# Graph attention with a mixture-of-experts layer on one core: shift the attention argument by the exact head maximum, clamp it at zero, and reorder VectorE's steps of a visit

## The edit

The one value `tops` (the largest over the heads) that was added to the destination scores and subtracted from the source scores is gone: the scores are plain copies. Rounding can now leave the argument of the exponential slightly above zero, and a new VectorE step `e_clamp` (128x16, minimum with 0) limits it; ScalarE waits for it instead of `e_shift`. The new step writes part 0 of `earg`, and the counter `b_estep` goes up four times a visit. The order of VectorE's steps is changed as well: `e_add`, which waits for ScalarE's copy of the scores, stands ahead of `make_ST` and `accumulate` instead of behind them, and the four small steps alternate with `make_ST`, `accumulate` and `one_hot`. ScalarE's instruction is a copy instead of an identity with a bias.

```diff
--- before.py
+++ after.py
@@ -243,7 +243,6 @@
         visit_tile, group_free, visit_group = visit_tables[0:1, :], visit_tables[32:33, 0:GROUPS + 1], visit_tables[64:65, :]
         visit_word = sb(graph, "visit_word", [65, VISITS], I32)[64:65, :]
         level = sb(graph, "level", [P, HEADS])
-        tops = sb(graph, "tops", [P, 2])
         npass_i = sb(graph, "npass_i", [P, 1], I32)
 
         BULK = 6
@@ -604,8 +603,6 @@
                 nc.vector.scalar_tensor_tensor(out=npass_i[:, :], in0=npass_f[:, 1:2], scalar=float(PASSES_MAX - 1), in1=late[:, :],
                                                op0=ALU.min, op1=ALU.add).then_inc(a_passes, 1)
                 step(nc.vector.tensor_copy(level[:, :], spread_all[:, 0, 0:HEADS]))
-                step(nc.vector.tensor_reduce(tops[:, 0:1], spread_all[:, 0, 0:HEADS], AX.X, ALU.max))
-                step(nc.vector.tensor_scalar(tops[:, 1:2], tops[:, 0:1], -1.0, None, ALU.mult))
                 dve.wait_ge(a_raw_root, 1)
                 step(nc.vector.reciprocal(rstd[:, :], rstd[:, :]))
                 dve.wait_ge(a_late, 16 * 2)
@@ -885,7 +882,7 @@
                     sp.wait_ge(b_kept, 16 * NE)
                     for i in range(2):
                         sp.wait_ge(b_back[i], 16 * len(range(i, NE, 2)))
-                    for done, total in ((b_group, GROUPS), (b_rows, PAIRS), (b_S, VISITS), (b_ST, VISITS), (b_dest, VISITS), (b_estep, 3 * VISITS),
+                    for done, total in ((b_group, GROUPS), (b_rows, PAIRS), (b_S, VISITS), (b_ST, VISITS), (b_dest, VISITS), (b_estep, 4 * VISITS),
                                         (b_arg, VISITS), (b_turned, NE), (b_turned_out, NE), (b_conv_ps, NE), (b_conv, NE), (b_p, VISITS), (b_msg, VISITS + 1), (b_sum, VISITS), (b_acc, VISITS), (b_es, VISITS),
                                         (b_astep, A_STEPS), (b_asquare, TOP * NA), (b_ahot, TOP * NA), (b_fstep, FIN_STEPS), (b_reset, NT), (b_rden, NB), (b_scaled, NT), (b_added, NT), (b_stats, NT), (b_var, len(SPANS)),
                                         (b_root, len(SPANS)), (b_ready, len(SPANS)), (b_xn, NT), (b_xT_ps, NT), (b_xT, NT), (b_log_ps, NT), (b_log, NT),
@@ -925,7 +922,7 @@
             def _(dve):
                 step = stepper(dve, b_vstep)
 
-                step(nc.vector.tensor_scalar(nodes[:, :, 0:HEADS], esed[:, :, HEADS:SH], tops[:, 0:1], None, ALU.add))
+                step(nc.vector.tensor_copy(nodes[:, :, 0:HEADS], esed[:, :, HEADS:SH]))
                 step(nc.vector.tensor_copy(passes_left[:, 0:1], npass_i[:, :]))
                 step(nc.vector.tensor_copy(reverse[:, :], reverse_i[:, :]))
                 npass = dve.value_load(npass_i[0:1, 0:1], min_val=1, max_val=PASSES_MAX)
@@ -986,20 +983,25 @@
 
                     def e_add(v, s, r):
                         dve.wait_ge(b_es, v + 1)
-                        dve.wait_ge(b_estep, 3 * v + 1)
+                        dve.wait_ge(b_estep, 4 * v + 1)
                         nc.vector.tensor_tensor(earg[:, s % 4, 0, :].rearrange("p (g h) -> p g h", g=G),
                                                 es_edge[:, s % 4, :, :], dest_sum[:, s % 4, :, 0:HEADS], ALU.add).then_inc(b_estep, 1)
 
                     def e_lrelu(v, s, r):
-                        dve.wait_ge(b_estep, 3 * v + 2)
+                        dve.wait_ge(b_estep, 4 * v + 2)
                         nc.vector.scalar_tensor_tensor(out=earg[:, s % 4, 1, :], in0=earg[:, s % 4, 0, :], scalar=SLOPE,
                                                        in1=earg[:, s % 4, 0, :], op0=ALU.mult, op1=ALU.max).then_inc(b_estep, 1)
 
                     def e_shift(v, s, r):
-                        dve.wait_ge(b_estep, 3 * v + 3)
+                        dve.wait_ge(b_estep, 4 * v + 3)
                         nc.vector.tensor_tensor(earg[:, s % 4, 2, :].rearrange("p (g h) -> p g h", g=G),
                                                 earg[:, s % 4, 1, :].rearrange("p (g h) -> p g h", g=G),
-                                                dest_sum[:, s % 4, :, HEADS:SH], ALU.subtract).then_inc(b_arg, 1)
+                                                dest_sum[:, s % 4, :, HEADS:SH], ALU.subtract).then_inc(b_estep, 1)
+
+                    def e_clamp(v, s, r):
+
+                        dve.wait_ge(b_estep, 4 * v + 4)
+                        nc.vector.tensor_scalar(earg[:, s % 4, 0, :], earg[:, s % 4, 2, :], 0.0, None, ALU.min).then_inc(b_arg, 1)
 
                     settled = [0]
 
@@ -1223,9 +1225,9 @@
                         take_aside(v + SUMMED - 1, aside_of(s))
                         at = acc[:, bass.ds(tile, 1), :].rearrange("p o c -> p (o c)")
                         nc.vector.tensor_tensor(at, at, psM[s % 2][:, 0:ROW], ALU.add).then_inc(b_acc, 1)
-                    written_out(VISITS, SR, [(e_sum, AHEAD), (look_up, AHEAD + 1), (make_ST, 0), (accumulate, AHEAD + 1 + MSG_TO_ACC),
-                                             (e_add, AHEAD), (e_lrelu, AHEAD), (one_hot, AHEAD + 1), (e_shift, AHEAD),
-                                             (message, AHEAD + 1), (finish, None), (ahead, None)], steps=FINISH)
+                    written_out(VISITS, SR, [(e_sum, AHEAD), (look_up, AHEAD + 1), (e_add, AHEAD), (make_ST, 0), (e_lrelu, AHEAD),
+                                                       (accumulate, AHEAD + 1 + MSG_TO_ACC), (e_shift, AHEAD), (one_hot, AHEAD + 1),
+                                                       (e_clamp, AHEAD), (message, AHEAD + 1), (finish, None), (ahead, None)], steps=FINISH)
                     dve.wait_ge(b_acc, VISITS)
                     dve.wait_ge(b_fstep, FIN_STEPS)
                     dve.wait_ge(b_log, NT)
@@ -1256,16 +1258,16 @@
                         act.wait_ge(b_group, group + 1)
                         if not early(v, 4):
                             act.wait_ge(b_arg, v - 3)
-                        nc.scalar.activation(es_edge[:, s % 4, :, :], ring[:, bass.ds(slot, 1), :, D:ROW].rearrange("p o g h -> p (o g) h"),
-                                             ACT.Identity, bias=tops[:, 1:2]).then_inc(b_es, 1)
+                        nc.scalar.copy(es_edge[:, s % 4, :, :],
+                                       ring[:, bass.ds(slot, 1), :, D:ROW].rearrange("p o g h -> p (o g) h")).then_inc(b_es, 1)
 
                     def exponent(v, s, r):
                         act.wait_ge(b_arg, v + 1)
                         if not early(v, MR):
                             act.wait_ge(b_sum, v - MR + 1)
-                        nc.scalar.activation(msg[:, s % MR, :, D:ROW], earg[:, s % 4, 2, :].rearrange("p (g h) -> p g h", g=G),
+                        nc.scalar.activation(msg[:, s % MR, :, D:ROW], earg[:, s % 4, 0, :].rearrange("p (g h) -> p g h", g=G),
                                              ACT.Exp)
-                        nc.scalar.activation(psP[s % 2][:, 0:G * HEADS], earg[:, s % 4, 2, :], ACT.Exp).then_inc(b_p, 1)
+                        nc.scalar.activation(psP[s % 2][:, 0:G * HEADS], earg[:, s % 4, 0, :], ACT.Exp).then_inc(b_p, 1)
 
                     def finish(i):
```

## What the kernel has to compute

```python
x = x + gnn(layernorm(x), W, a_src, a_dst, src, dst)     # x is 6250 x 256, 206250 edges sorted by dst
x = x + ffn(layernorm(x), gate, experts ...)             # 16 experts, top 2

def gnn(h, W, a_src, a_dst, src, dst):                   # 4 heads of 64
    z = jnp.einsum('ni,hid->nhd', h, W)
    es = jnp.einsum('nhd,hd->nh', z, a_src)
    ed = jnp.einsum('nhd,hd->nh', z, a_dst)
    e = es[src] + ed[dst]
    e = jnp.where(e >= 0, e, SLOPE * e)                  # SLOPE 0.01
    m = jax.ops.segment_max(e, dst, num_segments=N)
    ex = jnp.exp(e - m[dst])
    denom = jax.ops.segment_sum(ex, dst, num_segments=N)
    alpha = ex / denom[dst]
    return jax.ops.segment_sum(alpha[:, :, None] * z[src], dst, num_segments=N)
```

## Where the time went without the edit

| what | value |
|---|---|
| time, median of 3 runs | 2577.5 us (2576.06 to 2578.98) |
| profiled execution | 2578.98 us, its span 2577.3 us |
| busy share of the span | PE 72%, PEld 57%, DVE 68%, ACT 36%, POOL 70% |
| mean granted TensorE clock | 0.862 |
| gathers | 1553, the first at 99.8 us, the last at 2057.6 us |

### One profiled run, no edit

How to read it: one execution, slowest core, us unless ns; L and a number is a source line. 1 busy time by engine, 2 the same in 40 slices (tenths; PEclk the granted TensorE clock), 3 DMA queues, 4 the chain that set the end, 5 groups by cost and what they waited for, 6 DMA issues and landing times.

```text
span 2577.3 us, 58779 instructions
## 1 busy us (share of the span) xinstructions
PE 1847.3 (72%) x9402; PEld 1476.8 (57%) x9403; DVE 1758.4 (68%) x5234; ACT 917.8 (36%) x3459; POOL 1795.8 (70%) x1939
## 2 busy tenths in 40 slices
PE   6466667666667666667767666766676589999977
PEld 4345445555455555455545544555555479999975
DVE  6666767777677777676767788777778656533327
ACT  3444313222222222131222212554523245555547
POOL 6477777777777777777777777777777735555537
PEclk9688887888888888887787888888788879999998
DMA  9555555555555555555555555555555466755437
GB/s 347 184 147 155 156 155 152 151 144 157 152 147 157 154 149 150 153 154 148 143 157 151 146 140 135 145 145 138 142 151 138 127 189 200 218 187 171 153 122 254
DMA packets 219732, 416.57 MB, mean 162 GB/s; under 512 B 43062, under 2 KB 119649, under 8 KB 219019
## 3 DMA queue, kind: packets, MB, share of 16 engines
q0 software_dynamic: 87840, 243.68, 34.5%
q1 hardware_dynamic: 94408, 135.76, 17.5%
q10 hardware_dynamic: 37154, 33.83, 4.6%
HBM read 371.32 MB, written 40.45 MB: 160 GB/s over the span
## 4 chain that ended last, share of the span: by engine, by line
issue 20%; POOL 20%; PE 19%; DMA 13%; DVE 11%; SPq 6%; DVEq 3%; POOLq 2%; ACT 2%; ACTq 1%
POOL ring L912 19%; DMA ring<-z_table,src_idx 9%; PE psHd L1602 7%; PE psYd L1615 7%; DVE msg L1207 5%; DMA dst_bc<-dst_rows 3%; SPq L844 3%; PE psMb L1397 2%; SPq L845 2%; POOLq L907 2%; DVEq L1202 1%; PE psXd L1592 1%; DVE S L978 1%; DVE earg L1000 1%; DVE acc L1225 1%
## 5 line engine op out<-in xcount | busy, mean ns | idle before, releaser
L912 POOL DMA_INDIRECT ring<-z_table,src_idx x1553 | 1476.9, 951 | 490.1 <-issue 440.5
L1397 PE MATMUL psMb<-msg,S 128*128 128x260 f32 x3608 | 1140.4, 470 | 440.2 <-DVE msg L1207 439.5
L1397 PEld LDWEIGHTS psMb<-msg,S 128*128 128x128 f32 x3608 | 789.7, 230 | 606.7 <-DVE msg L1207 473.9
L1259 ACT ACTIVATE es_edge<-ring,tops 128x16 f32 x451 | 138.5, 307 | 1157.2 <-SPq L826 1076.2
L1207 DVE TENSOR_TENSOR msg<-ring,psPb 128x1024 f32<-128x1024 f32 x451 | 547.1, 1213 | 0.0
L990 DVE TENSOR_TENSOR earg<-es_edge,dest_sum 128x16 f32<-128x16 f32 x451 | 78.1, 173 | 377.7 <-ACT es_edge L1259 374.9
L978 DVE TENSOR_TENSOR S<-iota_f,psPb 128x512 f32<-128x512 f32 x451 | 308.9, 685 | 11.9 <-ACT psPb L1268 10.3
L1363 PEld LDWEIGHTS psEb<-node_thirds,ST 128*128 128x128 bf16 x1804 | 110.1, 104 | 226.4 <-issue 195.2
L1602 PE MATMUL psHd<-xT,w_sb 128*128 128x128 f32 x1728 | 214.2, 278 | 6.4 <-DVE xT L1702 6.4
L972 DVE TENSOR_SCALAR ST<-dst_bc,iota_p 128x512 bf16 x451 | 165.1, 366 | 75.8 <-issue 67.0
L1363 PE MATMUL psEb<-node_thirds,ST 128*128 x1804 | 119.0, 178 | 131.3 <-DVE earg L1000 90.9
(11 more groups left out here) (325 smaller groups left out, 1977.6 us busy)
## 6 DMA issues: line engine op xcount, KB each, us to landing
dst_bc<-dst_rows SPq DMA_DIRECT2D x202, 256.0 KB
w_all<-in_L_ffn_w_dram SPq DMA_DIRECT2D x60, 512.0 KB
ring<-z_table,src_idx POOLq DMA_INDIRECT x1553
side<-z_table SPq DMA_DIRECT2D x1280, 1.0 KB
b_sb<-in_L_ffn_b_dram ACTq DMA_DIRECT2D x108, 128.0 KB
got<-pair_rows SPq DMA_DIRECT2D x48, 256.0 KB, 4.2
z_table<-z_out SPq DMA_DIRECT2D x49, 130.0 KB, 7.4
early_rows<-conv ACTq DMA_DIRECT2D x49, 130.0 KB
```

Of the source, the lines that this page charges most:

```text
L912: nc.gpsimd.indirect_dma_start(ring[:, s, c, :], None, z_table, bass.IndirectOffsetOnAxis(ap=at, axis=0)).then_inc(b_landed[s], 16)
L1259: nc.scalar.activation(es_edge[:, s % 4, :, :], ring[:, bass.ds(slot, 1), :, D:ROW].rearrange("p o g h -> p (o g) h"), ACT.Identity, bias= ...
L1397: last = nc.tensor.matmul(psM[s % 2][:, 0:ROW], S[:, s % MR, c, :], msg[:, s % MR, c, :], start=c == 0, stop=c == G - 1)
```

## Forecast, written ahead of the run

The prediction took GpSimd's gathers in the edge loop to set the pace. Later VectorE messages would add 25 to 50 us, less what GpSimd's delay gives back: 2577.5 + 27 = 2604.5 us, between 2578 and 2640 us.

## Timing with the edit

The edit cost 1.3% of the run time.

| | before | after |
|---|---|---|
| time, median of 4 runs | 2578.24 us (2576.06 to 2581.43) | 2611.41 us (2608.85 to 2614.85) |
| profiled execution, and its span | 2578.98 us, 2577.3 us | 2606.38 us, 2604.8 us |
| first to last gather of the edge loop | 1957.9 us | 1987.7 us |
| mean granted TensorE clock | 0.862 | 0.88 |

The changed kernel is slower by 33.2 us; the ratio is 1.0129, with a 95% interval of 1.011 to 1.0146. The profiled executions differ by 27.4 us, and the whole of it lies in the edge loop, which takes 29.8 us more from its first gather to its last. The granted TensorE clock did not fall, so it is no cause of the loss.

What follows compares the result with a forecast made beforehand.

Steps and rivals of the forecast that it cites:

- GpSimd sets the pace and VectorE's idle time would not protect it: Edge loop: GpSimd's gathers and gaps fill 1915 of 1958 us; VectorE idles 374.9 us for scores, yet its messages end later.
- the loss falls on the groups at which GpSimd already waits: Edge loop's four-slot ring: most groups have slack; those where GpSimd already waits, mostly visited twice, have none: 25 to 50 us.
- The size of the waits at the start: GpSimd's gathers in the edge loop before the change: 41.4 us, in 112 waits, go to VectorE's message, which frees ring slots.
- 50 bursts of half to all of 0.95 us: GpSimd's 112 waits fall into some 50 bursts, each costing about half to all of 0.95 us: 25 to 50 us.
- the clamp by itself would cost little: VectorE, edge loop: a 128x16 step in 451 visits at 0.173 us, 78 us of work, which idle time holds five times.
- the order would cost by the 0.78 us of ST and the accumulation: VectorE: ST (0.366 us) and accumulation (0.417 us) now stand behind the score wait; where it waits, messages end 0.78 us later.
- the two parts add up: Where VectorE waits for scores, the message ends 0.78 us later by the reordering and 0.95 us with the clamp.
- the copies and the two dropped steps would not matter: Steps on copies and the two dropped steps of the first stage: worth under 1 us.

## Looking back

### Why the prediction was right in its total and wrong in some of its steps

The forecast of 2604.5 us, with a range of 2578 to 2640 us and slower at 0.75, holds the 2611.41 us that the changed kernel took after 2578.24 us.

**The main cause.** VectorE frees the slots of the gather ring later, and GpSimd, whose gathers set the pace, waits for them. Waits of over 0.5 us for a slot were 10 before and 34 after; less the 0.30 us that lie between any two gathers, they took 7.6 and 36.1 us. These 28.5 us are nearly all of the 29.8 us by which the edge loop grew from its first gather to its last; the gathers' own busy time stayed (1476.9 and 1474.0 us). 27 of the 34 waits are for slots of the 48 groups that are visited twice. In the kernel before such a slot was free 1.21 us before GpSimd wanted it, on average; in the changed one it was free 0.39 us too late.

**What makes VectorE late** is above all the accumulation behind the wait for the scores. Three kernels, each one move from the next, show it: with the clamp behind one_hot, e_shift ahead of one_hot and ST and the accumulation still ahead of the wait, the kernel took 8.0 us more than the kernel before; with the accumulation moved behind e_lrelu 27.4 us more; with ST moved behind e_add too, which is the changed kernel, 33.2 us more. So the accumulation's move cost 19.4 us. ST's 5.8 us are not clear of the noise.

**That GpSimd sets the pace and VectorE's idle time would not protect it: right.** VectorE waited 374.9 us for scores before and still 294.1 us after. That idle time lies in other turns than those that free a late slot: the slot of a group visited twice is freed on average 2.5 turns after VectorE last waited for scores (2.1 in the changed kernel).

**That the loss falls on the groups at which GpSimd already waits: wrong.** At the 10 slots for which the kernel before waits, the waits rose only from 7.6 to 10.6 us. The other 25.5 us fell on 26 slots for which GpSimd had not waited, mostly of groups visited twice, whose slack was used up.

**The size of the waits at the start: wrong.** The prediction took 41.4 us in 112 waits as the time that GpSimd lost to VectorE. Nearly all of these were the ordinary gap of 0.30 us between two gathers, which a release happened to end. Real waits were 10, with 7.6 us beyond that gap. The estimate of "50 bursts of half to all of 0.95 us" was built on that count. 34 real waits came out, with 1.06 us each beyond the gap (36.1 us / 34), and mostly elsewhere. The forecast of 27 us against 33.2 us measured is in part luck, as too many waits were taken and each too short.

**That the clamp by itself would cost little: about right for the place that it has in the change, but its price hangs on the place.** In the change one_hot (0.68 us) stands between e_shift, whose output the clamp reads, and the clamp, and the message starts 0.08 us behind the clamp. There the clamp cost 8.0 us in the old order, with e_shift ahead of one_hot, and 7.6 us in the new order (33.2 with it, 25.6 us without it). Right behind e_shift, in the old order, the same clamp cost 26.6 us (2603.84 us): the message started 0.39 us behind e_shift's start instead of 0.09 us, and the free turn (from one message to the next, without a wait and without steps of later layers) grew by 0.32 us. This counts more than once: with 2.5 turns since VectorE last waited, 0.3 us at the message's end and 2.5 times 0.32 us make an estimated 1.1 us, which is what the slack lost (1.23 to 0.09 us). The prediction priced the clamp at its own duration, 0.17 us, which cannot tell these places apart. With a second clamp right behind the first the kernel took 54.9 us more than before.

The Trainium skill, "VectorE: DVE Perf Modes", section "Rules for kernel authors", advises for chained operations to minimize the number of operations, not the semaphores. The second clamp, one operation more, agrees with it (28 us), though it also stands right behind the step that it reads. The two kernels with one clamp and ST and the accumulation ahead of the wait have the same operations and the same semaphores and differ by 18.6 us in the order alone (26.6 and 8.0 us); here the place of the dependent operation weighed more than the one operation added.

**That the order would cost by the 0.78 us of ST and the accumulation: the mechanism right, the rest of it missing.** The distance from e_add's start to the message's end grew by 0.95 us (2.26 to 3.21 us), as the sum had it. With the new order alone it was 3.12 us, and the kernel took 2602.87 us, 25.6 us more than before. But the order lengthened the free turn too, from 2.89 to 3.39 us, which the prediction left out. 0.27 us of idle time came to lie between e_add and ST, most likely register work that had hidden behind other steps, and e_add starts 0.35 us behind e_sum, whose output it reads, where ST started 0.16 us behind it before; no run takes either away by itself. Part was given back in turns without a wait that carry three or more steps of later layers, 4.96 us on average after 5.08 us.

**That the two parts add up: right, as far as the runs can tell.** The new order alone cost 25.6 us and the clamp behind one_hot 8.0 us, 33.6 us together, and the change cost 33.2 us. With the clamp right behind e_shift they would not add (26.6 and 25.6 us), but that is another place than in the change. A deeper ring, which should take the waits for slots away, was not tried.

**That the copies and the two dropped steps would not matter: right.** With only them the kernel took 2575.86 us, a ratio to the kernel before of 1.0001 (0.9991 to 1.001).

A rival that the traces rule out is a slower gather. The Trainium skill, "SBUF — State Buffer", section "Who interferes with whom", says that a tensor_scalar of VectorE may, in its two-port modes, shut GpSimd out of a shared port pair. The clamp is a tensor_scalar on SBUF; no effect of this kind is seen here, where the mean gather took 951 ns before, 949 ns with one clamp and the new order, and 947 ns with two clamps. With the waits for slots taken off, the edge loop lasts 1948 to 1952 us in all eight kernels that were timed, which leaves hardly room for any other cause.

### What to carry to other kernels

Where a ring couples a busy producer to a consumer that has idle time on average, look at the slots that are freed last (here those of items processed twice), measure how much earlier than needed they come free, and price a change there, not only at the slots that already wait. Go by how many turns in a row the consumer does without waiting, not by its total busy time against its total idle time. Before a step is moved behind a wait, ask what its length adds to the turns that free these slots. Price a small new step by the distance from start to start that it adds, and put a long independent step between it and the step that it reads from. And before counting gaps by their releaser, take off the gap that is there anyway. An experiment on one half of a change has to leave the step in the place that it has in the change; otherwise it prices something else.

### What the runs showed of the hardware that was not expected

A 128x16 VectorE step of 0.17 us starts 0.20 us behind the start of a small step whose output it reads, and a message that needs no output of the step in front of it starts 0.08 to 0.09 us behind that step's start in the kernel before, in the changed kernel and with the clamp behind one_hot. With the clamp right behind e_shift, the message came 0.19 us behind the clamp, though it doesn't read it; what held it there was not found.
